# Recommendation tower: ScalarE instead of VectorE writes the rounded parts of two layer-1 operands

### Which function is being tuned?

```python
e = stack([tbl_f[ids[:, f]] for f in range(26)], axis=1)         # 2048 x 26 x 128, float32
combined = concatenate([dense[:, None, :], e], axis=1)           # 27 features
z = concatenate([dense, einsum('bfd,bgd->bfg', combined, combined)[:, iu, ju]], axis=1)  # 351 pair products
h = concatenate([z, dense], axis=1)                              # 607 inputs
h = maximum(h @ W_top1 + b_top1, 0)                              # 512
h = maximum(h @ W_top2 + b_top2, 0)                              # 256
y = h @ W_top3                                                   # 2048 x 1
```

### Which lines change?

ScalarE's evacuation of a layer-1 chunk writes the chunk twice, once in float32 and once as the rounded `h1_high`; VectorE's cast goes. A new step of ScalarE, `split_inter_high`, rounds the three loaded chunks of the previous slab; it stands behind the last one-hot unit's bank and the conversion of the next slab's ids, ahead of the evacuation of layer 1's first chunk. VectorE keeps both subtractions, and in the last slab also the rounding of the loaded products.

```diff
-                    ins = nc.scalar.activation(h1[:, fill % H1_BUFFERS, :], bank[:, 0:SLAB], ACT.Relu, bias=b1s[:, fill:fill + 1])
+                    nc.scalar.activation(h1[:, fill % H1_BUFFERS, :], bank[:, 0:SLAB], ACT.Relu, bias=b1s[:, fill:fill + 1])
+                    ins = nc.scalar.activation(h1_high[:, fill, :], bank[:, 0:SLAB], ACT.Relu, bias=b1s[:, fill:fill + 1])
...
+            def split_inter_high(slab):
+
+                act.wait_ge(mlp_filled, total(slab, MLP_FILLS))
+                for c in range(PAIR_CHUNKS):
+                    loads = LAST_CHUNK_LOADS if c == PAIR_CHUNKS - 1 else 1
+                    act.wait_ge(inter_loaded[c], total(later(slab, 1), 16 * loads))
+                    nc.scalar.copy(inter_high[:, c, :], inter[:, c, :]).then_inc(inter_high_split, 1)
...
+                if not is_first(slab):
+                    split_inter_high(later(slab, -1))
                 mlp_of_previous(0)
...
-                    nc.vector.tensor_copy(h1_high[:, m, :], h1[:, m % H1_BUFFERS, :]).then_inc(h1_high_split, 1)
-                    dve.wait_ge(h1_high_split, total(slab, H1C, m + 1))
                     nc.vector.tensor_tensor(h1_low[:, m, :], h1[:, m % H1_BUFFERS, :], h1_high[:, m, :],
                                             ALU.subtract).then_inc(h1_split, 1)
...
-                    nc.vector.tensor_copy(inter_high[:, c, :], inter[:, c, :]).then_inc(inter_high_split, 1)
+                    if is_last(slab):
+                        nc.vector.tensor_copy(inter_high[:, c, :], inter[:, c, :]).then_inc(inter_high_split, 1)
```

More of the change, by code:

```diff
@@ L258, in build @@
         inter_split = sem("inter_split")
-        h1_high_split = sem("h1_high_split")
         h1_split = sem("h1_split")
```

### What did one profiled run look like?

How to read it: one execution, slowest core, us unless ns; L and a number is a source line. 1 busy time by engine, 2 the same in 40 slices (tenths; PEclk the granted TensorE clock), 3 DMA queues, 4 the chain that set the end, 5 groups by cost and what they waited for, 6 DMA issues and landing times.

```text
span 391.1 us, 8841 instructions
## 1 busy us (share of the span) xinstructions
PE 356.2 (91%) x3125; PEld 349.0 (89%) x3125; DVE 194.5 (50%) x519; ACT 162.2 (41%) x300; POOL 274.9 (70%) x279
## 2 busy tenths in 40 slices
PE   0555989999899999999999999999999999999987
PEld 0555979999799989999899989999899989999987
DVE  1488626774247640775247640775247640772213
ACT  2354474355323735245423725255423725235512
POOL 4787777777777777777777777777777777777000
PEclk9989799999999999999999999999999999999999
DMA  7999242642253322522253322632253222514030
GB/s 190 244 256 274 61 113 59 149 100 57 67 124 98 100 61 70 150 84 71 63 122 100 99 62 71 154 81 69 61 124 84 53 63 71 142 49 84 15 72 3
DMA packets 46283, 38.85 MB, mean 99 GB/s; under 512 B 32766, under 2 KB 39158, under 8 KB 46266
## 3 DMA queue, kind: packets, MB, share of 16 engines
q1 hardware_dynamic: 35390, 18.42, 19.3%
q0 software_dynamic: 8704, 17.84, 18.0%
q10 hardware_dynamic: 2172, 2.37, 2.4%
HBM read 33.06 MB, written 5.55 MB: 99 GB/s over the span
## 4 chain that ended last, share of the span: by engine, by line
POOL 60%; issue 19%; PE 7%; SPq 6%; DMA 6%; ACT 1%; POOLq 0%; ACTq 0%; DVE 0%
POOL rows L408 60%; SPq L292 5%; DMA hot_ids<-ids 3%; PE gram L743 2%; PE lookup L708 2%; DMA pair_products<-stage 1%; DMA rows<-tbl,idx 1%; DMA inter<-pair_products 1%; PE lookup L724 1%; PE mlp L767 0%; PE mlp L768 0%; PE mlp L769 0%; SPq L335 0%; PE lookup L767 0%; PE lookup L857 0%
## 5 line engine op out<-in xcount | busy, mean ns | idle before, releaser
L408 POOL DMA_INDIRECT rows<-tbl,idx x272 | 274.2, 1008 | 86.2 <-issue 82.3
L708 PE MATMUL lookup<-hot,table_high 125*128 125x256 f32 x576 | 147.7, 295 | 17.8 <-DVE table_low L582 13.7
L577 DVE TENSOR_SCALAR hot<-hot_rows 128x512 fp32r<-128x512 f16 (+1 forms) x320 | 109.8, 409 | 107.3 <-PE lookup L708 98.2
L708 PE MATMUL lookup<-hot,table_low 125*128 125x256 f32 x576 | 144.3, 289 | 0.0
L708 PEld LDWEIGHTS lookup<-hot,table_high 125*128 125x128 f32 x576 | 114.1, 198 | 19.5 <-issue 13.6
L708 PEld LDWEIGHTS lookup<-hot,table_low 125*128 125x128 f32 x576 | 114.1, 198 | 0.0
L743 PE MATMUL gram<-emb 128*104 128x104 f32 x1024 | 96.6, 255 | 1.1 <-ACT emb L280 0.6
L743 PEld LDWEIGHTS gram<-emb 128*104 128x104 f32 x1024 | 95.4, 172 | 1.6 <-issue 1.6
L472 ACT COPY stage<-gram 104x416 f32<-104x416 f32 x128 | 64.8, 506 | 31.8 <-PE gram L743 31.6
L280 ACT COPY emb<-lookup 128x512 f32<-128x512 f32 (+1 forms) x40 | 21.8, 544 | 104.6 <-PE lookup L708 101.3
L724 PE MATMUL lookup<-ident,rows 128*128 128x128 f32 x272 | 40.1, 277 | 12.7 <-ACT emb L283 9.3
(11 more groups left out here) (81 smaller groups left out, 277.3 us busy)
## 6 DMA issues: line engine op xcount, KB each, us to landing
pair_products<-stage SPq DMA_DIRECT2D x28, 169.0 KB
rows<-tbl,idx POOLq DMA_INDIRECT x272, 2.6
raw<-tbl SPq DMA_DIRECT2D x5, 448.0 KB
hot_ids<-ids SPq DMA_DIRECT2D x8, 256.0 KB, 3.4
raw<-tbl ACTq DMA_DIRECT2D x4, 448.0 KB
inter<-pair_products SPq DMA_DIRECT2D x15, 117.0 KB
hot_ids<-ids SPq DMA_DIRECT2D x8, 192.0 KB, 3.3
hot_ids<-ids SPq DMA_DIRECT2D x8, 128.0 KB, 3.3
```

The lines of the kernel that those rows point to most:

```text
L408: nc.gpsimd.indirect_dma_start(rows[h][:, n * EMBED:(n + 1) * EMBED], None, tables[f], bass.IndirectOffsetOnAxis(idx[:, tile, f:f + 1], ax ...
L577: nc.vector.tensor_scalar(hot[:, k, 0:n, :], hot_rows[:, first:first + n, :], float(k), None, ALU.is_equal).then_inc(hot_made, 1)
L708: last = nc.tensor.matmul(lookup[fill % LOOKUP_BANKS][:, n * SLAB:(n + 1) * SLAB], part[t][:, k * EMBED:(k + 1) * EMBED], hot[0:ROW_PARTS, ...
```

### What were the times without the change?

| what | value |
|---|---|
| measured time, median of 3 runs | 391.86 us (390.75 to 392.21) |
| profiled execution, its own time | 392.91 us |
| its span in the profile | 391.1 us |
| TensorE matmul busy | 356.2 us (91%) |
| VectorE busy | 194.5 us (50%) |
| ScalarE busy | 162.2 us (41%) |
| GpSimd busy | 274.9 us (70%) |
| chain that ended last: GpSimd gathers / issue | 60% / 19% |
| gathers (L408) | 272, mean 1008 ns, 82.3 us of issue between them |

### What was predicted before the run?

GpSimd's gathers were taken to set the end, TensorE one step behind with 3.3 us of slack: 391.9 + 13.3 of stall - 3.3 = 401.9, rounded to 401.5 us, range 396.5 to 405.

### What happened to the run time?

Run time went up by 1.1%.

With the change the kernel takes 395.94 us (median of 4 runs, 394.96 to 398.04) against 391.31 us (390.60 to 392.21): 4.6 us slower, ratio 1.0112 with a 95% interval from 1.0075 to 1.0148. The two profiled executions took 395.91 and 392.91 us of their own, so the traces account for 3.0 us.

The account below looks back on a forecast made before the run.

Parts of the forecast that it names:

- the stall: Layer 1's first chunk: TensorE's last three matmuls come about 1.9 us later in seven of eight slabs, 13.3 us.
- the third subtraction: VectorE, layer 1's first chunk: ends near 219.95 us, against 217.98 before, and gates TensorE's last three matmuls.
- The slack: TensorE against GpSimd's gathers: 3.3 us in all, near 0.5 us a slab; any new wait beyond it moves the end.
- Layer 1's output: Second ScalarE pass replaces a cast of about 0.3 us ahead of the same subtraction: nearly neutral, ScalarE has gaps.
- VectorE's relief: VectorE's 2 us less work a slab is off the path; shorter gathers were only the strongest way to the other side.

### Why was the prediction right in direction and too high?

**Main cause.** The kernel becomes 4.6 us slower (395.94 against 391.31 us) because TensorE has to wait in layer 1's first chunk for the first of VectorE's three subtractions, which needs ScalarE's first rounding: ScalarE rounds the loaded products only after copying the last one-hot bank and converting 768 ids, and TensorE works through its list in order. That is 1.96 us in a middle slab and 12.9 us in seven slabs. But before the change TensorE already waited for gathered rows later in each slab, because GpSimd's gathers set the pace; a TensorE that comes later finds the rows there. So most of the stall replaces that wait: a middle slab took 43.9 us at GpSimd's pace, TensorE alone needs 42.5 us, and with the stall it takes 44.4 us, only 0.5 us more than GpSimd allowed before. Leaving one gather of 17 out of most tiles, so that GpSimd no longer leads, makes the same change cost 12.4 us (383.73 to 396.16 us). With the roundings moved ahead of that copy and conversion, ScalarE does the same work and the kernel takes 391.2 us (392.3 us before, measured together with it).

**The stall was forecast well.** About 1.9 us a slab and 13.3 us in all were predicted, from the durations of the copy, the conversion and the subtraction. Measured are 1.93 to 1.96 us in six slabs, and 1.21 us in the last slab, where no ids are left to convert (a point that the prediction passed over): 12.9 us. One step of the working does not hold: the prediction let TensorE wait for the third subtraction, but its end, near 221.05 us in one middle slab, comes 0.2 us before TensorE gets there. TensorE waits for the first, until 220.43 us, and then needs 0.82 us for the six matmuls ahead of the third's. The two ways come out within 0.2 us of each other here, so the size was right partly by luck.

**The slack was sized wrong, and this is the step that failed.** The prediction gave TensorE 3.3 us of slack against GpSimd in all, near 0.5 us a slab. The runs give 8.3 us (392.00 to 383.73 us when gathers are left out), near 1.5 us a middle slab (43.93 against 42.46 us); in the pair of traces, where the kernel before took 1.6 us more than its median, the stall gave back 10.65 us. The stall of 12.9 us less 8.3 us is the 4.6 us measured. The prediction's own sum, 401.9 us and set down as 401.5, becomes 391.9 + 13.3 - 8.3 = 396.9 us with this term, 1 us above the measured 395.94. Two readings of the waits went wrong:

- The list of TensorE's waits had two entries of 3.3 us at the transposes, one for rows and one for ScalarE's copy of a bank, and only the first was counted. The second was a wait for rows too. In one middle slab the transpose at 231.78 us needs the bank that ScalarE copied at 226.94 us; the copy that the list names, begun at 231.11 us and ending just before, was that of another bank. After the change all nine transposes had run by 233.5 us, before ScalarE began that copy (233.71 us). With both entries counted, 391.9 + 12.9 - 6.6 would have been 398.2 us.
- Even 6.6 us is too little. TensorE's matmuls follow each other every 0.12 us but are recorded with 0.28 us each, so they overlap and a short wait between them is partly painted over: the nine transposes took 1.52 us longer before than after, and the listed idle among them is 0.94 us.

What would have come nearer to the slack is the weight-load row. In a 44.00 us window of the kernel before, matmuls are busy 43.04 us, which looks like 1.0 us free; weight loads are busy 42.29 us, 1.7 us free. With the gathers left out a slab takes 42.46 us in place of 43.93, 1.5 us less, and there the weight-load row keeps 0.2 us free (42.18 of 42.40 us) that are no slack: 1.7 less 0.2 is the 1.5 us measured. The Trainium skill (Perfetto Trace Analysis, "Identifying the Most-Contended Engine") says that matmul busy time is not a good measure of how close a kernel is to roofline, because pipelined instructions look smaller in the trace, and to judge TensorE's headroom by the share of peak arithmetic and by weight-load busy time. Here the matmul row errs the other way, towards busy (1.0 us free where 1.5 were measured), and the weight-load row is the nearer of the two.

**Layer 1's output was rightly called neutral.** With that part moved alone the kernel took 392.2 us (ratio 0.9983, 0.9959 to 1.0007); with the loaded products moved alone it took 396.5 us. The second ScalarE pass starts 0.37 us after the first, which itself lasts 0.47 us, and fits into the gaps of 0.26 to 0.94 us that ScalarE had there before. The Trainium skill (ScalarE: Activation LUTs, "What ACT_TABLE_LOAD costs") says that back-to-back activations overlap by about 93 ns; the trace agrees with 0.47 - 0.37 = 0.10 us.

**VectorE's relief brought nothing here,** as forecast: 16.9 us less VectorE work, and the mean gather went from 1008 to 1004 ns, about 1 us over 272 gathers, in a kernel where GpSimd no longer set the end.

### What carries over to other kernels?

When work moves to an engine with time to spare, look at its list of instructions, not at its busy share: what counts is what stands ahead of the moved work, and who waits behind it; the same copies one step earlier cost nothing. A new stall on an engine that runs nearly level with another first eats the waits that it had further on, so size that slack from the stretch itself (a run with the other engine's limit lifted, or the weight-load row) rather than from a list of waits. In such a list, check that a named releaser is one that the waiting instruction needs.

### What was not expected of the hardware?

- Where GpSimd leads, a little may be gained from VectorE's relief: with the roundings early the kernel took 391.2 us against 392.3 us (ratio 0.9973, 0.9954 to 0.9993), and its gathers took 1005 ns in place of 1008, some 0.8 us over 272. That the shorter gathers are the cause is not shown: each mean is from one execution, another kernel without the relief had 1011 ns (the one with added matmuls), and with a gather of 17 left out the mean was 1007 ns with and without the relief.
- TensorE's seven stalls of up to 1.7 us a wait did not lower its granted clock: 1.00 in windows of middle slabs with and without them, which is its upper level of 2.4 GHz.
